# Own stages for the steps that follow a visit, and the newest chunk of y later

## The diff under test

The steps of the chain behind a visit get new stages, so that a step on ScalarE that needs a step on VectorE stands one batch behind it; in the LAST chain the scales (VectorE) and the normalisation (ScalarE) stay together on stage 6. Visits of FIRST begin their chain 11 batches apart instead of 9. In `plan`, only the first pair of visits is interleaved now, and for the rows 1 to 5 the last step of the first half, which reads the newest chunk of y, comes after some steps of the second half.

```diff
 EVACUATE = 2
-ADD_X = 5
+TO_ROWS = 2
+ADD_X = 4
 LAST_COLUMN = 5
-ADD_H = 6
-STATS = 7
+ADD_H = 5
+STATS = 6
+DEVIATION = 7
+SCALES = 7
 NORMALISE = 8
+TO_COLUMNS = 8
 TURN_BACK = 10
-PART = 11
+DENSE = 10
+PART = 10
 BIAS = 12
-SPLIT_Y = 13
+HIGH_Y = 13
+LOW_Y = 13
 STORE_PART = 12
 LOAD_H = 15
-SPACING = 9
+SPACING = 11
...
 LAST_SUM = 2
-LAST_ROWS = 3
-LAST_STATS = 5
+LAST_ROWS = 2
+LAST_STATS = 4
+LAST_DEVIATION = 5
 LAST_SCALES = 6
+LAST_NORMALISE = 6
 LAST_STORE = 7
...
+LATE = {1: 6, 2: 4, 3: 2, 4: 1, 5: 1}
...
-    visits += [(FIRST, i, half) for i in range(2) for half in range(2)]
+    visits += [(FIRST, 0, half) for half in range(2)]
     steps += [(half, c, False) for c in range(chunks) for half in range(2)]
-    light = list(range(1, chunks))
-    steps += [(2, c, False) for c in light] + [(3, c, False) for c in light[:4]] + [(2, 0, True)]
-    steps += [(3, c, False) for c in light[4:]] + [(3, 0, True)]
-
-    for i in range(2, chunks):
+    for i in range(1, chunks):
+        halves = []
         for half in range(2):
...
-            steps += [(v, c, known) for _, v, c, known in sorted(order)]
+            halves.append([(v, c, known) for _, v, c, known in sorted(order)])
+        one, two = halves
+        if i in LATE:
+            late = LATE[i]
+            steps += one[:-1] + two[:late] + one[-1:] + two[late:]
+        else:
+            steps += one + two
```

More of the change, by code:

```diff
@@ L473, in beside @@
                     moments(nat, meanvar, bn_ready, stats_ready, e)
-                for e in due(FIRST, n, NORMALISE):
+                for e in due(FIRST, n, SCALES):
                     scales(e)
@@ L479, in beside @@
                     add_bias(e)
-                for e in due(FIRST, n, SPLIT_Y):
+                for e in due(FIRST, n, LOW_Y):
                     low_of_y(e)
@@ L601, in beside @@
                     last_column(e)
-                for e in due(FIRST, n, STATS):
+                for e in due(FIRST, n, DEVIATION):
                     deviation(e)
@@ L607, in beside @@
                     turn_back(e)
-                for e in due(FIRST, n, BIAS):
+                for e in due(FIRST, n, HIGH_Y):
                     high_of_y(e)
-                for f in due(LAST, n, LAST_STATS):
+                for f in due(LAST, n, LAST_DEVIATION):
                     last_deviation(f)
-                for f in due(LAST, n, LAST_SCALES):
+                for f in due(LAST, n, LAST_NORMALISE):
                     last_normalise(f)
@@ L796, in beside @@
             def beside(n):
-                for e in due(FIRST, n, EVACUATE):
+                for e in due(FIRST, n, TO_ROWS):
                     to_rows(e)
-                for e in due(FIRST, n, NORMALISE):
+                for e in due(FIRST, n, TO_COLUMNS):
                     to_columns(e)
-                for e in due(FIRST, n, TURN_BACK):
+                for e in due(FIRST, n, DENSE):
                     dense(e)
```

## The program it belongs to

```python
# layer 0
x1 = layernorm(x + 0.9 * (adj @ x) + 0.1 * h)
# layer 1
d = sum(adj, axis=1)
dinv = 1 / (sqrt(d) + 1e-8)
y = x1 @ W + b
out = layernorm(x1 + (adj * dinv[:, None] * dinv[None, :]) @ y)
```

## Where the time went without the edit

| what | value |
|---|---|
| time, median of 3 runs | 1620.78 us (1620.29 to 1621.58) |
| the profiled execution: its own time / span | 1624.87 us / 1622.8 us |
| TensorE busy (PE) | 1484.5 us, 91% |
| VectorE busy (DVE) | 1063.6 us, 66% |
| ScalarE busy (ACT) | 894.6 us, 55% |
| chain that ended last | PE 71%, DVE 14%, ACT 11%, issue 3%, DMA 1% |
| moved by DMA | 445.78 MB, mean 275 GB/s |
| mean granted clock of TensorE | 0.967 |

### Profiler output for the unedited kernel

The page is one execution under the profiler, slowest core; times in us unless marked ns, Lnnn a source line. Parts: engine busy times, 40 slices in busy tenths (PEclk is TensorE's granted clock), DMA queues, the critical chain, the costliest instruction groups (busy, mean ns, idle before and its releaser), DMA issues.

```text
span 1622.8 us, 16316 instructions
## 1 busy us (share of the span) xinstructions
PE 1484.5 (91%) x6464; PEld 1212.3 (75%) x6464; DVE 1063.6 (66%) x1009; ACT 894.6 (55%) x947; POOL 44.3 (3%) x88
## 2 busy tenths in 40 slices
PE   5887897999999999999999999999999998977765
PEld 4676686787888888888878878888888887765554
DVE  5886676567666656655576666657656766956555
ACT  6885555555555555444455554546545546745554
POOL 0000000000000000000000000000000000000000
PEclk9999898999999999999999999999999999998888
DMA  9998685688777777666778877878877878986850
GB/s 376 360 335 319 239 309 210 243 305 284 270 273 279 272 245 266 233 241 223 264 280 286 308 257 281 310 271 288 295 273 278 306 277 318 366 302 232 287 191 32
DMA packets 65514, 445.78 MB, mean 275 GB/s; under 512 B 7840, under 2 KB 8096, under 8 KB 14240
## 3 DMA queue, kind: packets, MB, share of 16 engines
q1 hardware_dynamic: 59040, 423.78, 73.1%
q0 software_dynamic: 6400, 20.98, 3.5%
HBM read 434.24 MB, written 10.49 MB: 274 GB/s over the span
## 4 chain that ended last, share of the span: by engine, by line
PE 71%; DVE 14%; ACT 11%; issue 3%; DMA 1%; ACTq 0%; POOLq 0%; POOL 0%; SPq 0%; DVEq 0%
PE acc L749 47%; PE acc L758 22%; DVE low L368 10%; ACT high L525 7%; DMA x_raw<-in_x_dram 1%; ACT normed L593 1%; DVE bn L393 1%; ACT x_raw L512 1%; PE nat L793 1%; ACT normed L559 1%; DVE x_sum L355 1%; ACT std L585 0%; DVE acc_sb L450 0%; PE nat L767 0%; ACT side L540 0%
## 5 line engine op out<-in xcount | busy, mean ns | idle before, releaser
L368 DVE TENSOR_TENSOR low<-adj_in,high 128x2048 fp32r<-128x2048 f32 x400 | 907.4, 2288 | 502.1 <-ACT high L525 501.6
L525 ACT CAST high<-adj_in 128x2048 fp32r<-128x2048 f32 x400 | 754.7, 1919 | 269.4 <-PE acc L749 238.6
L749 PE MATMUL acc<-high,x_split 128*128 128x512 f32 x2304 | 651.3, 403 | 74.5 <-ACT high L525 71.1
L749 PEld LDWEIGHTS acc<-high,x_split 128*128 128x128 f32 x2304 | 439.9, 193 | 175.8 <-issue 53.6
L749 PE MATMUL acc<-high,y_split 128*128 128x512 f32 x1792 | 510.4, 397 | 30.1 <-ACT high L525 30.1
L749 PEld LDWEIGHTS acc<-high,y_split 128*128 128x128 f32 x1792 | 341.0, 191 | 106.4 <-issue 35.2
L758 PE MATMUL acc<-low,x_split 128*128 128x512 f32 x1152 | 368.4, 395 | 0.0
L758 PE MATMUL acc<-low,y_split 128*128 128x512 f32 x896 | 297.9, 394 | 0.0
L758 PEld LDWEIGHTS acc<-low,x_split 128*128 128x128 f32 x1152 | 220.7, 192 | 47.4
L758 PEld LDWEIGHTS acc<-low,y_split 128*128 128x128 f32 x896 | 171.0, 191 | 36.4
L573 ACT ACTIVATE y_split<-nat,dinv_all 128x128 fp32r<-128x128 f32 x56 | 16.0, 368 | 71.1 <-DVE nat L424 71.1
(11 more groups left out here) (58 smaller groups left out, 340.2 us busy)
## 6 DMA issues: line engine op xcount, KB each, us to landing
adj_in<-in_adj_dram SPq DMA_DIRECT2D x400, 1024.0 KB, 5.3
part_scratch<-normed POOLq DMA_DIRECT2D x19, 256.0 KB, 5.4
x_raw<-in_x_dram SPq DMA_DIRECT2D x8, 512.0 KB, 7.7
h_in<-in_L_gnn_h_dram POOLq DMA_DIRECT2D x16, 256.0 KB, 4.3
part_in<-part_scratch POOLq DMA_DIRECT2D x16, 256.0 KB, 5.6
out_dram<-normed POOLq DMA_DIRECT2D x16, 256.0 KB, 4.7
normed<-part_scratch POOLq DMA_DIRECT2D x8, 256.0 KB, 4.3
part_scratch<-h_in POOLq DMA_DIRECT2D x5, 256.0 KB, 5.3
```

The costliest lines, as they stand in the source:

```text
L368: nc.vector.tensor_tensor(low[:, t, :, :], adj_in[:, t, :, :], high[n % HIGHS][:, :, :].bitcast(F32), ALU.subtract).then_inc(low_ready, 1)
L525: nc.scalar.copy(high[n % HIGHS][:, :, :], adj_in[:, t, :, :]).then_inc(high_ready, 1)
L749: last = nc.tensor.matmul(to, split[:, k * BATCH + s, u, :], high[n % HIGHS][:, s, :], start=begins_here and s == 0 and u == 1, stop=False)
```

## Timing with the edit

The edit saved 5.7% of the run time.

The changed kernel takes 1528.97 us (median of 4 runs, 1527.58 to 1530.06) against 1621.18 us for the kernel before on the same chip: a ratio of 0.9428, with a 95% interval of 0.9412 to 0.9444, or 92.2 us less. I had forecast 56 us less.

What follows compares the result with a forecast made beforehand. The prediction took TensorE to set the pace mid-run, with losses at both ends from waits and a lower clock. It summed 1620.8 - 25 (start) - 27 (end) - 4 (middle) = 1565 us, range 1543 to 1590 us.

Steps and rivals of the forecast that it cites:

- the mechanism at the end: Last visits: statistics one batch ahead spare ScalarE waits behind VectorE's low part, about one low part per visit; 27 us.
- the term of 25 us for the start: Run's start: spacing 11, the newest chunk held back and new stages cut TensorE's two 10.3 us waits for y; 25 us.
- the 4 us for the middle: Middle of the run, where TensorE sets the pace: little to be had, 4 us.
- busy without a gap: Middle of the run, 600 to 800 us: TensorE never idle, 905 matmuls in 200 us, 0.221 us each.
- The slower case: VectorE's three pieces hold ScalarE some 2 us longer on 15 visits, later y eats start gain; about 1640 us; slower 0.04.

## Review

### Why the prediction was wrong

The direction was right and the mechanism at the end was right; the gain at the start and in the middle was sized too small. The step that failed is the term of 25 us for the start: it was taken from TensorE's waits for y, and the freeing of ScalarE from its waits for VectorE, though named, got no price of its own, there or in the 4 us for the middle. The two terms came to 29 us, and 66 us were measured.

**The main cause.** The kernel became faster because ScalarE waits less for VectorE inside one batch: from 122 to 400 us its four waits in the chain behind a FIRST visit fell from 78.7 to 26.2 us. ScalarE makes the high part of every batch, in order; while it stands before a small step whose operand VectorE makes only after its own low part of that batch (2.29 us), the next high part is not made, and with three slots TensorE soon has nothing to multiply. With the stages of the FIRST chain put back alone the kernel took 1585.19 us, 56.2 us above the changed kernel; with those of the LAST chain put back alone, 1560.34 us, 31.4 us above. With the new stages, but the sum with x on its old stage and the old order and spacing, it took 1549.43 us, which is 72.9 us of the gain by itself. If the 31.4 us of the LAST chain are taken off, the stages of the FIRST chain give an estimated 41.5 us with the old order and spacing, against 56.2 us with the new. The Trainium skill, page "TensorE: Matmul & The Clock Gate", section "Architectural detail: the array is 16× 32×32, not 1× 128×128", says that ScalarE's and VectorE's queues are strictly first in, first out. The trace agrees: behind a wait of 3.84 us and the normalisation of 1.50 us, ScalarE's next high part starts only at their end.

**The start: 25 us forecast, 46.4 us measured** by the end of the eighth FIRST visit (batch 128 of 400). Two errors made this. The first is the cause. I built the term on the two waits of 10.3 us for the split y before TensorE turns the next visit's sums, and saw the spacing as their cure. It is their cure: with the old stages and the new spacing and order they were down to 0.4 us. But this alone gained only 8.5 us by batch 128, since ScalarE's waits for VectorE stayed (83.4 us) and TensorE waited 16.0 us for high parts instead. The new stages alone, with the sum with x on its old stage and the old order and spacing, gained 26 us by then, though 13.1 of the 20.6 us of waits for y stayed. Both together gave the 46.4 us. Over the whole run, on top of the new stages, the spacing is worth about 18.5 us, the new order about 10 us, and the stage of the sum with x about 5 us. These parts do not add up to the gain, since each removes waits that another would have removed too.

The second error is that the idle time was counted in part and the clock not at all. I named the lower granted clock and gave it no term. From 122 to 400 us TensorE was idle for 32.3 us in all, more than the 25 us taken. It did 1073 matmuls there; at the 0.221 us each of the steady stretch they need 237.1 of the 278 us, so an estimated 40.9 us were lost to idle time and the low clock together.

**The middle: 4 us forecast, 19.8 us measured** from batch 128 to the end of the first LAST visit (batch 358). I read "busy without a gap" from one stretch, 600 to 800 us, and carried it to all of 400 to 1400 us. TensorE's waits there were to be read in the trace of before:

```profile
PE acc L749 <- ACT high L525: 11.0, 7, 2.8
PE side L785 <- ACT normed L559: 3.8, 3, 1.3
```

Of these 14.8 us, 8.0 us lie between 800 and 1000 us, where the granted clock is 0.97 too, and 6.8 us between 1200 and 1400 us, where the last FIRST chain meets the LAST visits. The stages of the FIRST chain took them away: with these put back, TensorE waits 12.2 us and 2.5 us again between 400 and 1380 us, and the batches from 128 to 358 take 907.3 us, as before the change (907.1 us).

**The end: 27 us forecast, 29.0 us measured** over the last 42 batches. The statistics moved one batch ahead, and the sum, the statistics and the shift of three visits met on one VectorE batch, as forecast: ScalarE's wait for the statistics fell from 57.5 to 14.7 us and that for the shift rose from 41.1 to 53.4 us. The net, 30.5 us, is close to the time gained. That the number came so near is in part luck: about one low part of 2.29 us for each of 15 waits would be 34 us, and the 27 us have no working of their own. The 53.4 us that are left for the shift were not tried.

**The slower case** (VectorE's three pieces on one batch cost 2 us a visit more than was saved, and the later y eats the gain) did not occur. The added wait for the shift is 12.3 us over 16 visits, 0.8 us each, against 42.8 us that went, and the later y is a gain in itself. Nor was its 1640 us the sum of its terms: 15 waits of 2 us more would have given 1651 us, or 1647 us with the 4 us of the middle.

### What to carry to other kernels

In a software pipeline over engines that work in order, place each dependent small step by the order in which the engines reach one batch: if the consumer's engine reaches the batch before the producer's, put it a batch later, or it holds up the main work of its engine. Where one engine's wait seems to name the culprit, look at what its releaser had itself been waiting for; here the spacing and the new order closed the wait for y, but with the old stages that gained only 8.5 us by batch 128, since ScalarE's waits stayed. Size such a gain by idle time plus the loss of clock (the time of a stretch less that of its matmuls at the full pace), over every stretch in which the chain runs, not only where the waits are longest.

### What the runs showed of the hardware

Behind both waits of 10.3 us for y, TensorE's clock was still low after work had resumed, so these waits cost more than their length. In the kernel before, around the second of them (view of stretches, columns as above):

```profile
250.00:260.40 10.40, 10.14 (x50) 7.99 (x48) 7.30 (x4) 7.06 (x6) 0.54 (x1) 1.00 0.90 314
260.40:270.70 10.30, 0.00 (x0) 0.02 (x1) 6.80 (x11) 5.20 (x7) 0.00 (x0) 0.61 0.42 150
270.70:276.20 5.50, 5.49 (x15) 4.51 (x16) 3.36 (x3) 2.04 (x10) 0.00 (x0) 0.50 0.00 0
276.20:284.00 7.80, 7.80 (x36) 6.38 (x35) 6.49 (x13) 3.02 (x3) 0.54 (x1) 1.00 0.80 286
```

TensorE was idle for 10.3 us; the clock fell within that time, and for the next 5.5 us, with TensorE busy again, it was 0.50, that is 1.2 instead of 2.4 GHz. In the timeline of the same kernel, the first eight matmuls of a batch behind the wait and the eight of the next batch, at the full clock:

```profile
271.45 3.76 PE L749 MATMUL acc<-high,x_split 128*128 128x512 f32 x8
...
276.49 2.00 PE L749 MATMUL acc<-high,x_split 128*128 128x512 f32 x8
```

Eight matmuls of the same form took 3.76 us instead of 2.00 us; behind the first wait they took 3.76 us as well, at a granted clock of 0.51 over the 6.0 us from 167.9 us on. The Trainium skill, page "TensorE: Matmul & The Clock Gate", section "What's actually happening", describes a gate on the array's clock with the two levels of 1.2 and 2.4 GHz; the granted clocks of 0.50 and 1.00 here agree.

The DMA share in these rows falls to 0.42 and then to 0.00. The loads stop too, since each needs a slot of the ring that a multiplied batch gives back. With the waits gone, the stretch from 122 to 204 us moves 377 GB/s at a DMA share of 1.00, against 280 GB/s and 0.75 before.
